# Causal attention on one core: diagonal score tiles in 32-row parts of unequal length, and every causal mask added in VectorE's maxima

## The chip, the cores and the metric

The program runs on one core of one Trainium2 chip, in one launch. The metric is device time in microseconds (us), the median of several executions. Inputs and outputs lie in HBM; the engines are TensorE (PE, whose weight loads are listed as PEld), VectorE (DVE), ScalarE (ACT), GpSimd (POOL) and SyncE (SP, which only issues DMAs here).

## The reference, cut to what matters

The input x is 8 sequences of 1024 tokens, 256 wide. The change is inside the attention of 16 heads of width 16:

```
y = layernorm(layernorm(x)) * ln_w + ln_b
q, k, v = y @ wq, y @ wk, y @ wv                  # 16 heads of 16
scores = q @ k.T / sqrt(16) + triu(-inf, k=1)     # causal, 1024 x 1024 per head
out = softmax(scores) @ v  ->  @ wo  + residuals
# then a router picks 1 of 8 experts per token, an MLP of 256 -> 512 -> 256 with gelu, and the residual
```

## The kernel before, in words

There are four stages, one after the other: projections() writes q, k and v to HBM (q and k each as three bfloat16 parts whose sum keeps float32 precision); attention(); routing(); mlp(). Only attention() changes.

attention() works on 32 groups: 8 sequences times 16 heads, four heads (GH) to a group. For each group it makes all scores twice.

**First pass (fills).** fill_buffer() (L896) computes the scores of a tile of 128 queries against all keys up to the tile's end, (tile + 1) * 128 columns, with queries on the output partitions. The 8 query tiles of 4 heads are packed into 22 fills a group (ITEMS, L601): tile 0 and tile 1 with four heads in a fill, tiles 2 and 3 with two, tiles 4 to 7 with one. Two PSUM buffers of two banks each take turns. VectorE's largest() (L870) takes the negated row maximum of each fill: for tiles 0 to 3 by one TENSOR_REDUCE for all heads of the fill (L881), for tiles 4 to 7 by one tensor_tensor_reduce per fill, which adds a table `causal` (0, and -1e30 above the diagonal in its last 128 columns) while it takes the maximum (L883). The latter shows in the profile as a CUSTOM_DVE_ANT_0 and a short DVE_READ_ACCUMULATOR2_ANT. For tiles 0 to 3 the mask is added on TensorE instead: a product of the identity with a 128x128 mask, accumulated into the last 128 columns (L918).

**Between the passes.** When all maxima of a half (512 queries) are there, GpSimd's split_max() splits them into three bfloat16 parts (L764 to L770), TensorE turns them (turn_max(), L928, "m0" and "m1" for the halves), ScalarE copies them out (L824) and a DMA puts them as three more rows under the stacked q (`qst`).

**Second pass (steps).** scores() (L932) computes the scores again with keys on the output partitions and the maxima already subtracted, in steps of up to 512 columns in three PSUM banks. ScalarE takes the exponential of a step (L835) into `pT`; GpSimd's hide() sets what lies above the diagonal to 0 (L776). weigh() (L950) multiplies by v and accumulates in the last PSUM bank, one head per 32 output partitions, in float32. Half 0 has units of 512, 384, 256 and 128 columns; half 1 has four of 512 and then 512, 384, 256, 128. The last four of each half hold the diagonal.

**Strips.** Each product is issued as four matmuls of 32 output partitions each (STRIP), for partitions 0, 32, 64 and 96. All four of a set have the same number of columns. The last of the set carries the semaphore increment (L920, L930, L948, L968).

**Order.** Each engine executes its instructions in the written order. PATTERN (L617) is the sequence of fills (F), steps (S) and weighings (W) of one group; ITEM_ORDER (L625) says which item each fill takes and STREAM (L619) which step each S takes. The fills run one group ahead (LEAD = 22): during group g the fills of group g + 1 are made, so 22 fills stand alone before the first step, and the last group has none. W runs two units behind (LAG). EARLY says after which of the 22 leading fills the first "m0" is turned. Before a fill TensorE waits until the fill two places earlier has been reduced (`drained`, L903); before a step until the step three places earlier has been copied out (`step_taken`, L941); VectorE waits on `filled` (L875), ScalarE on `step_ready` (L834) and `pv_done` (L833).

Of the kernel before, what the change touches and what calls it, by code (L numbers as in the profile page):

```python
# [13 lines left out]
P = 128  # L14
# [4 lines left out]
ALU = mybir.AluOpType  # L19
# [11 lines left out]
CH = 512  # L31
# [4 lines left out]
GH = 4  # L36
# [566 lines left out]
NI = len(ITEMS)  # L603
STACKS = 3
SB = 3
FEEDS, RESIDUALS = 6, 4
EAGER, INVERT_LAST = 4, 2


def columns(c, j):  # L610
# [3 lines left out]

PATTERN = ("FSFSSFSWSFSSWFSSSFWSFSSFWSFSSFSWSFSSWFSSFSWSSFSFSWSSFSFSWSFS"  # L617
           "SFSWSFSSFSWSFSW")
STREAM = [(0, 0, 1), (0, 1, 1), (0, 2, 1), "m1", (0, 3, 1), (1, 0, 1), (1, 1, 1), (1, 2, 1), (1, 3, 1), (2, 0,  # L619
# [4 lines left out]
OWNER = {"m0": 1, "m1": 0}  # L624
ITEM_ORDER = [0, 5, 1, 20, 4, 7, 3, 2, 13, 14, 15, 19, 21, 6, 18, 10, 12, 11, 17, 8, 16, 9]  # L625
LEAD, LAG = 22, 2
PLACE, INVERT, EARLY = 3, 2, 11


def whose(entry, group):  # L630
# [20 lines left out]
def attention(nc, psum, c, stacks, vrows, feed, tail, experts, resident, experts_in):  # L651
# [3 lines left out]
    with ExitStack() as ctx:  # L655
# [29 lines left out]
        @block.sync  # L685
        def _(sp):
            def load_v(group):
                wait(sp, v_placed, group - 1)
                src = vrows[group // 2, :, (group % 2) * GH * HD:(group % 2 + 1) * GH * HD]
                sp.dma_start(vraw[:, group % 2], src.rearrange("(t p) n -> p t n", p=P)).then_inc(v_in[group % 2], 16)  # L690

            def load_max(group, half):

                wait(sp, step_taken, NUMBER[group, "m%d" % half] + 1)
                dst = qst[KROWS:MROWS, group % STACKS, half]
                sp.dma_start(dst.rearrange("a h (t n) -> a (h t) n", n=P), mT[:, half]).then_inc(m_in[half], 16)
# [12 lines left out]
            for group in range(GROUPS):  # L709
                if not OWNER["m1"]:  # L710
                    load_max(group, 1)
                if group:
                    store(group - 1, 1)
                if group + 1 < GROUPS:
                    wait(sp, pv_done, NU * group)
                    load_v(group + 1)
                if group + 2 < GROUPS:
                    load_stack(sp, stacks, group + 2)
                if group % 2 == 0 and group:
                    load_sums(sp, tail, group // 2 - 1)  # L720
                if group % 2 and group > 1:
                    store_inverted(sp, tail, group // 2 - 1)
                if group == GROUPS - 1:
                    sp.wait_ge(pv_done, NU * group)
# [12 lines left out]
        @block.gpsimd  # L737
        def _(pool):
# [11 lines left out]

            def place(group):

                wait(pool, pv_done, NU * (group - 1))
                wait(pool, v_in[group % 2], 16 * (group // 2 + 1))
                pool.tensor_copy(vst[:, group % 2].rearrange("p t (h w) -> p (t h) w", w=VW)[:, :, 0:HD],
                                 vraw[:, group % 2].rearrange("p t (h d) -> p (t h) d", d=HD)).then_inc(v_placed, 1)

            def split_max(group, half):
# [4 lines left out]
                wait(pool, drained, group * NI + HALF_DONE[half] + 1)  # L763
# [41 lines left out]
        def _(act):  # L805
            def evacuate(group, half):

                wait(act, pv_done, NU * group + (4, NU)[half])
# [10 lines left out]
            def turned_max(group, half):  # L819

                number = NUMBER[group, "m%d" % half]
                wait(act, step_ready, number + 1)
                wait(act, m_in[half], 16 * group)
                act.activation(mT[:, half], psum[0:PARTS * GH * CT, 4 + number % SB, 0:P], ACT.Copy  # L824
                               ).then_inc(step_taken, 1)

            def exponential(group, entry):
# [2 lines left out]
                cols = columns(*UNITS[n])  # L830
                if h0 == 0:

                    wait(act, pv_done, NU * group + n - 2)  # L833
                wait(act, step_ready, number + 1)  # L834
# [34 lines left out]
        def _(dve):  # L869
            def largest(fill):  # L870
# [4 lines left out]
                wait(dve, filled, fill + 1)  # L875
# [3 lines left out]
                if tile < CT:  # L879
                    src = flat[:, 0:n * cols].rearrange("p (h n) -> p h n", h=n) if tile < 2 else src[:, :, 0:cols]  # L880
                    dve.tensor_reduce(dst, src, X, ALU.max, negate=True).then_inc(drained, 1)  # L881
                else:
                    dve.tensor_tensor_reduce(masked_row[:, buf, 0:cols], flat[:, 0:cols], causal[:, S - cols:S], -1.0, 3e38,  # L883
                                             ALU.add, ALU.min, dst).then_inc(drained, 1)

            dve.wait_ge(causal_set, 2)
            for fill in range(NI * GROUPS):
# [7 lines left out]
        def _(pe):  # L895
            def fill_buffer(fill):  # L896
# [6 lines left out]
                wait(pe, drained, fill - 1)  # L903
                cols = (tile + 1) * P
                dst = psum[:, 2 * buf:2 * buf + 2].rearrange("p b n -> p (b n)")
                for a in range(n):
# [3 lines left out]
                    for t0 in range(0, cols, 512):  # L910
                        t1 = min(cols, t0 + 512)
                        for c0 in range(0, P, STRIP):
                            mm = pe.matmul(dst[c0:c0 + STRIP, at0 + t0:at0 + t1], q[:, c0:c0 + STRIP],  # L913
                                           kst[0:KROWS, slot, h, t0:t1], start=True, stop=(t1 < cols or tile >= CT),
                                           skip_group_check=True)
                    if tile < CT:
# [3 lines left out]
                mm.then_inc(filled, 1)  # L920

            def turn_max(group, half):
                number = NUMBER[group, "m%d" % half]
# [1 line left out]
                wait(pe, step_taken, number + 1 - SB)  # L925
                flat = mparts[:, half].rearrange("p a m -> p (a m)")
                for c0 in range(0, 4 * GH * CT, STRIP):
                    mm = pe.matmul(psum[c0:c0 + STRIP, 4 + number % SB, 0:P], flat[:, c0:c0 + STRIP], identb[:, :],  # L928
                                   start=True, stop=True)
                mm.then_inc(step_ready, 1)  # L930

            def scores(group, entry):  # L932
                n, h0, nh = entry
# [7 lines left out]
                wait(pe, step_taken, number + 1 - SB)  # L941
                for a in range(nh):
                    for c0 in range(0, P, STRIP):
                        mm = pe.matmul(psum[c0:c0 + STRIP, 4 + number % SB, a * cols:(a + 1) * cols],  # L944
                                       kst[0:MROWS, slot, h0 + a, j * P + c0:j * P + c0 + STRIP],
                                       qst[0:MROWS, slot, half, h0 + a, CH - cols:CH],
                                       start=True, stop=True)
                mm.then_inc(step_ready, 1)  # L948

            def weigh(unit):  # L950

# [10 lines left out]
                else:  # L962
                    wait(pe, step_taken, NUMBER[group, LAST_STEP[n]] + 1)
                for h in range(GH):
                    mm = pe.matmul(psum[32 * h:32 * h + 32, 7, CH - cols:CH], vst[:, group % 2, j, h * VW:(h + 1) * VW],  # L965
                                   pT[:, n % 3, h, 0:cols], start=(j == 0), stop=(j == 4 * half + 3),
                                   skip_group_check=True)
                mm.then_inc(pv_done, 1)  # L968

            pe.wait_ge(pad_set, 1)  # L970
            for fill in range(LEAD):
# [608 lines left out]
```

## Time and profile before

| what | value |
|---|---|
| device time, median of 3 runs | 1549.5 us (1548.08 to 1550.52) |
| the profiled execution's own time | 1550.24 us |
| its span, first to last instruction | 1548.5 us |
| PE busy in the span | 1409.3 us (91%) |
| DVE busy | 1135.8 us (73%) |
| ACT busy | 961.6 us (62%) |
| POOL busy | 454.6 us (29%) |
| first matmul of a fill (L913), first of a step (L944) | at 226.22 us, at 251.67 us |
| end of the last weighing (L965) | at 1066.67 us |

The attention stage is from about 226 to 1067 us, and of it 226 to 252 us are the 22 leading fills. A busy share counts an engine as busy from an instruction's start to its end; matmuls of different strips and sets overlap, so for PE the share alone does not say how much more it could do. Columns of the views: a line of the instructions by line and shape gives count, busy time in us, the mean duration of one in ns, and the idle time before them with what ended it; a line of the timeline gives the start and length in us of a run of equal instructions, and in brackets the idle time ahead of it.

### The profile page before, as it was taken

Reading aid. Unit: us, or ns where it says so; the run is one execution under the profiler, and the core shown is the slowest. Engines: PE = TensorE matmul, PEld = TensorE weight load, DVE = VectorE, ACT = ScalarE, POOL = GpSimd, SP = SyncE. Lnnn points to the kernel's source line nnn. Section 1 sums busy time; section 2 is a strip of 40 time slices with the busy share of each in tenths; the row PEclk is TensorE's granted clock in tenths of the full one; section 3 lists DMA queues with packets and bytes.
Section 4 is the critical chain, followed back from the end, with each engine's and each line's share of the span. In section 5 each row is a group of like instructions: output and inputs, shape, how many; then the busy total and the mean of one; then the engine's idle time right before and its main releaser. Section 6 shows DMA issues by size and latency. Waiting matters only on the chain. (4 is left out here: it accounts for less than half of the span.)

```text
span 1548.5 us, 51241 instructions
## 1 busy us (share of the span) xinstructions
PE 1409.3 (91%) x20871; PEld 992.0 (64%) x20871; DVE 1135.8 (73%) x2416; ACT 961.6 (62%) x1884; POOL 454.6 (29%) x837
## 2 busy tenths in 40 slices
PE   4999958999999999999999999995888749999997
PEld 2666523666665675656666665652777639999996
DVE  5888838888888888888888888880688735555553
ACT  3777524778888787878888877885011125555553
POOL 3222401222232323222323232322255532222222
PEclk9999977999999999999999999998788859999999
DMA  6999695686758584847576767635576132222220
GB/s 158 281 281 286 195 213 85 158 185 139 113 88 118 85 108 82 113 78 117 89 105 96 98 95 98 98 55 185 164 242 214 56 97 74 67 70 74 69 67 27
DMA packets 212873, 194.38 MB, mean 126 GB/s; under 512 B 72861, under 2 KB 177694, under 8 KB 212512
## 3 DMA queue, kind: packets, MB, share of 16 engines
q1 hardware_dynamic: 181968, 163.66, 52.0%
q0 software_dynamic: 6528, 16.92, 3.0%
q10 hardware_dynamic: 24144, 10.52, 2.6%
q8 instruction: 167, 2.74, 0.8%
q14 instruction: 66, 0.54, 0.1%
HBM read 112.90 MB, written 78.40 MB: 124 GB/s over the span
## 5 line engine op out<-in xcount | busy, mean ns | idle before, releaser
L835 ACT ACTIVATE pT<-psum 128x512 f32<-128x512 f32 (+2 forms) x1248 | 629.9, 570 | 162.3 <-PE psum L944 153.2
L883 DVE CUSTOM_DVE_ANT_0 masked_row<-psum,causal 128x1024 bf16<-128x1024 f32 (+3 forms) x512 | 508.0, 1020 | 80.7 <-PE psum L913 74.0
L913 PE MATMUL psum<-kst,qst 96*32 96x512 bf16 (+3 forms) x6144 | 436.5, 333 | 27.4 <-POOL mparts L743 17.6
L944 PE MATMUL psum<-qst,kst 99*32 99x512 bf16 (+3 forms) x6144 | 445.8, 326 | 6.5 <-issue 4.9
L965 PE MATMUL psum<-pT,vst 128*32 128x512 f32 (+3 forms) x3072 | 338.3, 486 | 5.7 <-issue 4.8
L776 POOL TENSOR_SCALAR_AFFINE_SELECT pT<-pT 128x512 f32<-128x512 f32 x256 | 161.5, 637 | 533.6 <-ACT pT L835 533.6
L913 PEld LDWEIGHTS psum<-kst,qst 96*32 96x32 bf16 x6144 | 212.1, 97 | 136.7 <-issue 25.1
L944 PEld LDWEIGHTS psum<-qst,kst 99*32 99x32 bf16 x6144 | 190.4, 96 | 157.9 <-issue 56.8
L881 DVE TENSOR_REDUCE mneg<-psum 128x4 f32<-128x512 f32 (+2 forms) x192 | 195.5, 1045 | 50.1 <-PE psum L918 46.1
L1535 PE MATMUL psum<-hT_m,w1t 128*128 128x128 f32 x1152 | 142.5, 277 | 0.0
L1535 PEld LDWEIGHTS psum<-hT_m,w1t 128*128 128x128 f32 x1152 | 136.6, 194 | 0.1
L1548 PE MATMUL psum<-w_sb,gT 128*128 x576 | 136.3, 380 | 0.0
L1419 POOL DMA_INDIRECT out<-orow,token_m x72 | 70.9, 985 | 216.2 <-DVE orow L1464 216.2
L965 PEld LDWEIGHTS psum<-pT,vst 128*32 128x32 f32 x3072 | 103.2, 110 | 38.4 <-issue 10.1
L1496 ACT ACTIVATE gT<-pre 128x512 f32<-128x512 f32 x72 | 45.3, 629 | 128.7 <-DVE pre L1447 128.7
L568 PE MATMUL psum<-yT,wqkv 128*128 128x512 f32 x256 | 116.6, 609 | 5.2 <-DVE rest L419 2.8
L918 PE MATMUL psum<-mask,identb 128*32 128x128 bf16 x2048 | 117.8, 224 | 0.3 <-issue 0.3
L1548 PEld LDWEIGHTS psum<-w_sb,gT 128*128 128x128 f32 x576 | 103.9, 190 | 11.4 <-issue 0.3
L1447 DVE TENSOR_TENSOR pre<-psum,b1s 128x512 f32<-128x512 f32 x72 | 49.8, 692 | 56.5 <-PE psum L1535 56.5
L568 PEld LDWEIGHTS psum<-yT,wqkv 128*128 128x128 f32 x256 | 49.8, 196 | 62.9 <-issue 56.8
L1168 PE MATMUL psum<-wo_sb,aT 128*128 128x256 f32 x256 | 76.4, 466 | 15.0 <-DVE aT L1231 15.0
L1458 DVE TENSOR_TENSOR o<-psum,b2s 128x256 f32<-128x256 f32 x72 | 30.6, 425 | 75.0 <-PE psum L1548 75.0
(139 smaller groups left out, 1463.7 us busy)
## 6 DMA issues: line engine op xcount, KB each, us to landing
qst<-qparts SPq DMA_DIRECT2D x192, 128.0 KB, 6.6
kst<-kparts SPq DMA_DIRECT2D x192, 128.0 KB, 7.0
attn_dram<-oT SPq DMA_DIRECT2D x64, 256.0 KB, 7.1
qparts<-parts SPq DMA_DIRECT2D x64, 192.0 KB, 4.4
kparts<-parts SPq DMA_DIRECT2D x32, 384.0 KB, 5.4
rows_m<-dealt SPq DMA_DIRECT2D x72, 130.0 KB, 2.1
xt<-L_attn_x_in SPq DMA_DIRECT2D x16, 512.0 KB, 5.7
xz_dram<-xz SPq DMA_DIRECT2D x16, 512.0 KB, 4.2
```

Source lines behind the costliest of these rows:

```text
L568: last = pe.matmul(psum[:, m], wqkv[:, m // 2, k, (m % 2) * P:(m % 2 + 1) * P], yT[:, u, k], start=(k == 0), stop=(k == DK - 1))
L776: pool.affine_select(out=part, in_=part, compare_op=ALU.is_ge, fill=0.0, base=0, pattern=[[0, GH], [1, P]], channel_multiplier=-1).then_in ...
L835: act.activation(pT[:, n % 3, h0:h0 + nh, 0:cols], psum[:, 4 + number % SB, 0:nh * cols].rearrange("p (h n) -> p h n", h=nh), ACT.Exp, sca ...
L881: dve.tensor_reduce(dst, src, X, ALU.max, negate=True).then_inc(drained, 1)
L883: dve.tensor_tensor_reduce(masked_row[:, buf, 0:cols], flat[:, 0:cols], causal[:, S - cols:S], -1.0, 3e38, ALU.add, ALU.min, dst).then_inc ...
L913: mm = pe.matmul(dst[c0:c0 + STRIP, at0 + t0:at0 + t1], q[:, c0:c0 + STRIP], kst[0:KROWS, slot, h, t0:t1], start=True, stop=(t1 < cols or ...
L918: mm = pe.matmul(dst[c0:c0 + STRIP, at0 + cols - P:at0 + cols], identb[:, c0:c0 + STRIP], mask[:, :], start=False, stop=True, skip_group_c ...
L944: mm = pe.matmul(psum[c0:c0 + STRIP, 4 + number % SB, a * cols:(a + 1) * cols], kst[0:MROWS, slot, h0 + a, j * P + c0:j * P + c0 + STRIP], ...
L965: mm = pe.matmul(psum[32 * h:32 * h + 32, 7, CH - cols:CH], vst[:, group % 2, j, h * VW:(h + 1) * VW], pT[:, n % 3, h, 0:cols], start=(j = ...
L1168: mm = pe.matmul(psum[:, 2 * (n % 2) + t // 2, (t % 2) * D:(t % 2 + 1) * D], aT[:, n % 2, k, t * P:(t + 1) * P], c["wo"][:, k], start=(k = ...
L1535: mm = pe.matmul(psum[:, 2 + u % 2, f * P:(f + 1) * P], w1t[:, u % 2, k * FF + f * P:k * FF + (f + 1) * P], hT[:, u % 2, k], start=(k == 0 ...
L1548: mm = pe.matmul(psum[:, 4 + u % 2, 0:D], gT[:, u % 2, k], w2[:, bass.ds(e * (FK * D) + k * D, D)], start=(k == 0), stop=(k == FK - 1))
```

## The change

- fill_buffer(): in the set that holds the diagonal, the four strips compute only the columns up to their own 32 rows' end, so strips 0 to 3 are 96, 64, 32 and 0 columns shorter. The mask products (L918) are no longer issued for any tile (MASKED_FROM = 0). Every strip of the last set of a head increments `filled`.
- largest(): all tiles use the tensor_tensor_reduce with the `causal` table, one instruction per head, so 32 a group where there were 6 reduces and 16 tensor_tensor_reduces. For tiles 2 to 7 it waits for its own head only; for tiles 0 and 1 for all heads of the fill.
- scores(): in the diagonal units strip c0 leaves out its first c0 columns, so strips 0 to 3 are 0, 32, 64 and 96 columns shorter. What ScalarE and VectorE then read there is what the bank held before; the mask hides it.
- All four matmuls of a set increment the semaphores; the values waited for are multiplied by STRIPS = 4 (by heads for `drained`).
- PATTERN, ITEM_ORDER and EARLY have new values, and "m0" stands one step earlier.

```
-PATTERN = ("FSFSSFSWSFSSWFSSSFWSFSSFWSFSSFSWSFSSWFSSFSWSSFSFSWSSFSFSWSFS"
-           "SFSWSFSSFSWSFSW")
+PATTERN = ("FSSFSWSFSFSSWSFSSFWSFSSWFSSSFWSSFSFSSFSWSFSSFWSSFSFSWSSFSSFS"
+           "WSSFSFSWFSSFWSW")
-          1), (7, 3, 1), (8, 0, 1), "m0", (8, 1, 1), ...
+          1), (7, 3, 1), "m0", (8, 0, 1), (8, 1, 1), ...
-ITEM_ORDER = [0, 5, 1, 20, 4, 7, 3, 2, 13, 14, 15, 19, 21, 6, 18, 10, 12, 11, 17, 8, 16, 9]
+ITEM_ORDER = [9, 0, 2, 16, 4, 1, 20, 19, 7, 8, 11, 3, 5, 14, 17, 21, 15, 18, 10, 6, 13, 12]
-PLACE, INVERT, EARLY = 3, 2, 11
+PLACE, INVERT, EARLY = 3, 2, 16
+HEADS_OF = [ITEMS[k][2] if ITEMS[k][0] >= MASKED_FROM else 1 for k in ITEM_ORDER]
+def parts_upto(fill):
+    return fill // NI * sum(HEADS_OF) + sum(HEADS_OF[:fill % NI])
...
# largest()
+                    for a in range(n):
+                        at0 = a * cols if tile < 2 else a * 512
+                        wait(dve, filled, STRIPS * (parts_upto(fill) + (a + 1 if tile > 1 else n)))
+                        dve.tensor_tensor_reduce(masked_row[:, buf, a * cols:(a + 1) * cols], flat[:, at0:at0 + cols],
+                                                 causal[:, S - cols:S], -1.0, 3e38, ALU.add, ALU.min, dst[:, a:a + 1]
+                                                 ).then_inc(drained, 1)
...
# fill_buffer()
+                            end = t1 if t1 < cols or tile < MASKED_FROM else cols - P + c0 + STRIP
+                            mm = pe.matmul(dst[c0:c0 + STRIP, at0 + t0:at0 + end], q[:, c0:c0 + STRIP],
+                                           kst[0:KROWS, slot, h, t0:end], start=True,
+                                           stop=(t1 < cols or tile >= MASKED_FROM), skip_group_check=True)
+                            if t1 == cols and tile >= MASKED_FROM:
+                                mm.then_inc(filled, 1)
...
# scores()
+                        skip = c0 if j >= 4 * half else 0
+                        mm = pe.matmul(psum[c0:c0 + STRIP, 4 + number % SB, a * cols + skip:(a + 1) * cols],
                                        kst[0:MROWS, slot, h0 + a, j * P + c0:j * P + c0 + STRIP],
+                                       qst[0:MROWS, slot, half, h0 + a, CH - cols + skip:CH],
                                        start=True, stop=True)
-                mm.then_inc(step_ready, 1)
+                        if a == nh - 1:
+                            mm.then_inc(step_ready, 1)
```

## Rows read from the trace of the kernel before

**Rows 1.** Busy time by stretch: twenty groups, and the quickest single one.

```profile
core 0: us, PE busy (x) PEld busy (x) DVE busy (x) ACT busy (x) POOL busy (x), PEclk, DMA share, GB/s
370.40:876.70 506.30, 497.53 (x10973) 318.24 (x10968) 440.58 (x771) 414.72 (x861) 144.21 (x344) 1.00 0.65 98
...
701.50:726.10 24.60, 24.60 (x556) 16.54 (x552) 21.83 (x39) 20.74 (x45) 7.77 (x20) 1.00 0.64 101
```

**Rows 2.** TensorE's timeline, six stretches of one group: when successive sets start.

```profile
606.17 1.08 PE L965 MATMUL psum<-pT,vst 128*32 128x512 f32 x8
...
607.71 0.45 PE L913 MATMUL psum<-kst,qst 96*32 96x512 bf16 x8
607.99 0.50 PE L944 MATMUL psum<-qst,kst 99*32 99x384 bf16 x8
608.31 0.39 PE L913 MATMUL psum<-kst,qst 96*32 96x512 bf16 x4
...
611.43 0.23 PE L918 MATMUL psum<-mask,identb 128*32 128x128 bf16 x4
611.49 0.23 PE L913 MATMUL psum<-kst,qst 96*32 96x128 bf16 x4
```

**Rows 3.** Instructions by line and shape, of 370.4 to 876.7 us.

```profile
L918 PE MATMUL psum<-mask,identb 128*32 128x128 bf16 x1280 | 71.6, 220 | 0.3 <-issue 0.3
...
L883 DVE CUSTOM_DVE_ANT_0 masked_row<-psum,causal 128x640 bf16<-128x640 f32 x80 | 65.8, 822 | 28.4 <-PE psum L913 28.4
L881 DVE TENSOR_REDUCE mneg<-psum 128x2 f32<-128x1024 f32 x40 | 49.0, 1224 | 1.7 <-PE psum L918 0.2
L881 DVE TENSOR_REDUCE mneg<-psum 128x2 f32<-128x768 f32 x40 | 36.5, 954 | 3.3 <-PE psum L918 2.3
L883 DVE DVE_READ_ACCUMULATOR2_ANT mneg<- 128x1 f32 x320 | 26.7, 83 | 0.0
L881 DVE TENSOR_REDUCE mneg<-psum 128x4 f32<-128x1024 f32 x20 | 24.3, 1217 | 0.0
L881 DVE TENSOR_REDUCE mneg<-psum 128x4 f32<-128x512 f32 x20 | 13.9, 694 | 11.9 <-PE psum L918 11.9
```

**Rows 4.** Who waited for whom, of 370.4 to 876.7 us: total, times, longest.

```profile
DVE masked_row L883 <- PE psum L913: 44.8, 107, 3.1
...
DVE mneg L881 <- PE psum L918: 14.4, 31, 1.6
```

**Rows 5.** TensorE's timeline where one strip runs behind the other three.

```profile
943.81 0.39 PE L944 MATMUL psum<-qst,kst 99*32 99x512 bf16 x3
943.83 0.22 PE L918 MATMUL psum<-mask,identb 128*32 128x128 bf16 x1
...
943.95 0.22 PE L918 MATMUL psum<-mask,identb 128*32 128x128 bf16 x1
944.01 0.38 PE L944 MATMUL psum<-qst,kst 99*32 99x512 bf16 x1
```

**Rows 6.** Timeline: a fill's matmuls, then two maxima on VectorE, one behind the other.

```profile
600.47 0.44 PE L913 MATMUL psum<-kst,qst 96*32 96x512 bf16 x8
...
600.97 0.82 DVE L883 CUSTOM_DVE_ANT_0 masked_row<-psum,causal 128x640 bf16<-128x640 f32 x1 [0.28 <-PE psum L913]
601.72 0.09 DVE L883 DVE_READ_ACCUMULATOR2_ANT mneg<- 128x1 f32 x1
601.72 1.22 DVE L883 CUSTOM_DVE_ANT_0 masked_row<-psum,causal 128x1024 bf16<-128x1024 f32 x1
602.86 0.08 DVE L883 DVE_READ_ACCUMULATOR2_ANT mneg<- 128x1 f32 x1
```

**Rows 7.** GpSimd's timeline: the split of one half's maxima.

```profile
251.52 0.20 POOL L764 CAST mparts<-mneg 128x16 bf16<-128x16 f32 x1 [13.94 <-DVE mneg L883]
...
252.36 0.22 POOL L770 TENSOR_TENSOR mparts<-mrest,mparts 128x16 bf16<-128x16 f32 x1
```

**Rows 8.** Timeline at the end of the 22 leading fills.

```profile
250.86 0.30 PE L913 MATMUL psum<-kst,qst 96*32 96x128 bf16 x4 [0.77 <-DVE mneg L883]
```

More of the change, by code:

```diff
@@ L605 @@
 SB = 3
+STRIPS = P // STRIP
+MASKED_FROM = 0
 FEEDS, RESIDUALS = 6, 4
@@ L714, in _ @@
                 if group + 1 < GROUPS:
-                    wait(sp, pv_done, NU * group)
+                    wait(sp, pv_done, STRIPS * NU * group)
                     load_v(group + 1)
@@ L723, in _ @@
                 if group == GROUPS - 1:
-                    sp.wait_ge(pv_done, NU * group)
+                    sp.wait_ge(pv_done, STRIPS * NU * group)
                     sp.wait_ge(tail["rsum_out"], 16 * (PAIRS - 1))
@@ L751, in place @@
             def place(group):
-                wait(pool, pv_done, NU * (group - 1))
+                wait(pool, pv_done, STRIPS * NU * (group - 1))
                 wait(pool, v_in[group % 2], 16 * (group // 2 + 1))
@@ L762, in split_max @@
                 p1, p2, p3 = (mparts[:, half, part] for part in range(PARTS))
-                wait(pool, drained, group * NI + HALF_DONE[half] + 1)
+                wait(pool, drained, parts_upto(group * NI + HALF_DONE[half] + 1))
                 pool.tensor_copy(p1, m).then_inc(m_chain, 1)
@@ L806, in evacuate @@
             def evacuate(group, half):
-                wait(act, pv_done, NU * group + (4, NU)[half])
+                wait(act, pv_done, STRIPS * (NU * group + (4, NU)[half]))
                 wait(act, oT_out[half], 16 * group)
@@ L821, in turned_max @@
                 number = NUMBER[group, "m%d" % half]
-                wait(act, step_ready, number + 1)
+                wait(act, step_ready, STRIPS * (number + 1))
                 wait(act, m_in[half], 16 * group)
@@ L831, in exponential @@
                 if h0 == 0:
-                    wait(act, pv_done, NU * group + n - 2)
-                wait(act, step_ready, number + 1)
+                    wait(act, pv_done, STRIPS * (NU * group + n - 2))
+                wait(act, step_ready, STRIPS * (number + 1))
                 act.activation(pT[:, n % 3, h0:h0 + nh, 0:cols],
@@ L874, in largest @@
                 cols = (tile + 1) * P
-                wait(dve, filled, fill + 1)
                 src = psum[:, 2 * buf:2 * buf + 2]
@@ L878, in largest @@
                 dst = mneg[:, group % 2, tile // CT].rearrange("p (h t) -> p h t", t=CT)[:, h0:h0 + n, tile % CT]
-                if tile < CT:
+                if tile < MASKED_FROM:
+                    wait(dve, filled, STRIPS * parts_upto(fill + 1))
                     src = flat[:, 0:n * cols].rearrange("p (h n) -> p h n", h=n) if tile < 2 else src[:, :, 0:cols]
@@ L882, in largest @@
                 else:
-                    dve.tensor_tensor_reduce(masked_row[:, buf, 0:cols], flat[:, 0:cols], causal[:, S - cols:S], -1.0, 3e38,
-                                             ALU.add, ALU.min, dst).then_inc(drained, 1)
+                    for a in range(n):
[4 more added lines that the diff above has]
+                                                 ).then_inc(drained, 1)
             dve.wait_ge(causal_set, 2)
@@ L902, in fill_buffer @@
                     wait(pe, stack_in[slot], 192 * (group // STACKS + 1))
-                wait(pe, drained, fill - 1)
+                wait(pe, drained, parts_upto(fill - 1) if fill else 0)
                 cols = (tile + 1) * P
@@ L912, in fill_buffer @@
                         for c0 in range(0, P, STRIP):
[L913 to L916, printed above, removed]
+                            end = t1 if t1 < cols or tile < MASKED_FROM else cols - P + c0 + STRIP
[4 more added lines that the diff above has]
+                                mm.then_inc(filled, 1)
+                    if tile < MASKED_FROM:
                         for c0 in range(0, P, STRIP):
@@ L919, in fill_buffer @@
                                            mask[:, :], start=False, stop=True, skip_group_check=True)
-                mm.then_inc(filled, 1)
+                            if a == n - 1:
+                                mm.then_inc(filled, 1)
             def turn_max(group, half):
@@ L927, in turn_max @@
                 for c0 in range(0, 4 * GH * CT, STRIP):
-                    mm = pe.matmul(psum[c0:c0 + STRIP, 4 + number % SB, 0:P], flat[:, c0:c0 + STRIP], identb[:, :],
-                                   start=True, stop=True)
-                mm.then_inc(step_ready, 1)
+                    pe.matmul(psum[c0:c0 + STRIP, 4 + number % SB, 0:P], flat[:, c0:c0 + STRIP], identb[:, :],
+                              start=True, stop=True).then_inc(step_ready, STRIPS * STRIP // (4 * GH * CT))
             def scores(group, entry):
@@ L943, in scores @@
                     for c0 in range(0, P, STRIP):
-                        mm = pe.matmul(psum[c0:c0 + STRIP, 4 + number % SB, a * cols:(a + 1) * cols],
+                        skip = c0 if j >= 4 * half else 0
+                        mm = pe.matmul(psum[c0:c0 + STRIP, 4 + number % SB, a * cols + skip:(a + 1) * cols],
                                        kst[0:MROWS, slot, h0 + a, j * P + c0:j * P + c0 + STRIP],
-                                       qst[0:MROWS, slot, half, h0 + a, CH - cols:CH],
+                                       qst[0:MROWS, slot, half, h0 + a, CH - cols + skip:CH],
                                        start=True, stop=True)
-                mm.then_inc(step_ready, 1)
+                        if a == nh - 1:
+                            mm.then_inc(step_ready, 1)
             def weigh(unit):
@@ L964, in weigh @@
                 for h in range(GH):
[L965 to L968, printed above, removed]
+                    pe.matmul(psum[32 * h:32 * h + 32, 7, CH - cols:CH], vst[:, group % 2, j, h * VW:(h + 1) * VW],
+                              pT[:, n % 3, h, 0:cols], start=(j == 0), stop=(j == 4 * half + 3),
+                              skip_group_check=True).then_inc(pv_done, 1)
             pe.wait_ge(pad_set, 1)
```

2 rows, old and new, of the table STREAM are left out of this document.

## The prediction, made before the changed kernel was run

> **What bounds the kernel now.** I read the busy time by stretch first, then the instructions by line and shape, then the timelines of TensorE and VectorE, then the waits. Only the attention stage changes, and of it the 31 group iterations that hold both passes. A group has 16 head tiles with a mask product of four matmuls, 64 in all; 1280 of them stand between 370.4 and 876.7 us [rows 3], so that stretch is 20 groups of 506.3 / 20 = 25.3 us. The reader is to see three things there.
>
> TensorE is the bound: it is busy 497.5 of 506.3 us at full granted clock (2.4 GHz), and in the quickest group 24.60 of 24.60 us [rows 1]. Is that streaming or only overlap? From 607.71 to 608.31 us two sets of 512 and 128 columns and two of 384, 1408 columns, start in 0.60 us [rows 2], 0.426 ns a column. A group has 4 x 128 x (1 + ... + 8) = 18,432 columns in the first pass and as many in the second, 15.7 us together; the masks are 16 sets that start 0.06 us after each other [rows 2], 0.9 us; the rest of the 24.6 us is weighing, whose 512-column units are 8 matmuls in 1.08 us [rows 2]. I take TensorE's own work as 24.5 us a group, which leaves 0.8 us of stalls.
>
> VectorE is second: 440.6 / 20 = 22.0 us busy a group [rows 1]; it waited 44.8 + 14.4 us for fills [rows 4], 3.0 us a group. ScalarE has 414.7 / 20 = 20.7 us. GpSimd has 7.2 us and bounds nothing.
>
> **The mask products go.** 16 sets x 0.057 us (between 0.06 by the starts in [rows 2] and 71.6 / 20 / 64 = 0.056 by their busy time spread over the matmuls [rows 3]) = 0.9 us a group off the bounding engine, with nothing beside them to hide in. Term: -0.9 us.
>
> **Unequal parts.** In a diagonal set the strips drop 96, 64, 32 and 0 columns in the first pass and 0, 32, 64 and 96 in the second. Does a set cost its longest strip or its mean? The trace has no unequal sets, but it has strips that ran apart: at 943.81 us three strips are already in the next step (L944, x3) while the fourth starts a mask product at 943.83 and another at 943.95, and comes to its own L944 only at 944.01 [rows 5]. So each strip has its own place in the work, at least 0.20 us apart, and matmuls start and end out of the written order. Then what counts is each strip's total. A group has 32 diagonal sets in either pass, and over a pair of them every strip drops 96 columns: 32 x 96 x 0.426 ns = 1.31 us. Below, it is 0 if sets are held together. I take 1.0: where no diagonal step stands (units 4 to 7 of half 1, 16 of 41 steps) the fills push the fourth strip back by 0.04 us a set, past the 0.20 us that the trace shows, and each wait of TensorE closes the strips up again. Term: -1.0 us (0 to -1.31).
>
> The Trainium skill speaks against this term: "TensorE: Matmul & The Clock Gate", section "Part 3: Packing small matmuls", says that matmuls start and end strictly in program order, also across tiles of the array. By that rule a short strip could not start the next set ahead of the long one for long, and the term would be near 0; the row at 943.81 us disagrees, and the measurement decides.
>
> **VectorE's maxima.** Six reduces a group go: busy (49.0 + 36.5 + 24.3 + 13.9) / 20 = 6.2 us [rows 3]; from start to start one takes about 0.08 us less than its busy time, as a maximum of 1024 columns does (1.22 us, but the next comes after 602.86 - 601.72 = 1.14) [rows 6], so 5.7 us. Sixteen maxima of 128 to 512 columns come. No short one is in the trace; 640 columns take 601.72 - 600.97 = 0.75 us and 1024 take 1.14 [rows 6], so 1.02 ns a column and 0.10 us fixed: 0.23, 0.36, 0.49 and 0.62 us, 1.70 us for one head and 6.8 us for four. VectorE grows by 1.1 us a group. That is the low end; if short ones hide neither their tail nor the read of the accumulator (0.822 - 0.75 and 0.083 us [rows 3, 6]), it is 1.1 + 16 x 0.155 = 3.6 us. I take 1.1, because the read starts in the same 0.01 us as the next maximum [rows 6]. So VectorE stands at 23.1 us by busy time. Of that, a tail and an accumulator read (0.155 us) are seen alone only where it then waits, 107 + 31 times in 20 groups [rows 4], 1.0 us a group; if it never waits it needs 22.0 - 1.0 + 1.1 = 22.1 us.
>
> That puts VectorE (22.1) beside TensorE (24.5 - 0.9 - 1.0 = 22.6). What was covered by 3.0 us of waiting now has 1.8 us in a period of 23.9, with only two fill buffers between the engines. I charge 0.4 us of new TensorE stalls for it, between 0 and the whole 1.1. Waiting per head instead of per fill starts VectorE earlier on four fills a group; I count that inside these bounds. Term: +0.4 us.
>
> **Moved steps.** "m1" now stands after two fills instead of three. Behind it on TensorE wait all later fills, steps and weighings. Its input is the split of the last fill's maxima, 251.52 to 252.36 + 0.22 = 1.06 us on GpSimd [rows 7]. If TensorE is on VectorE's heels, the second fill starts when that last maximum is out, and until the turn it has a fill of four 128-column sets, a step and a weighing of 256 columns: 4 x 0.055 + 0.22 + 0.43 = 0.87 us; before it had a fill of two 512-column sets with masks, two steps, a fill of four 256-column sets with masks and a step, about 1.9 us. So the turn can stall by 0.2 to 0.3 us where there was none, or not at all where VectorE is ahead. Term: +0.1 us (0 to 0.3). "m0" has three fills between its last maximum and its turn, some 3 us against 1.06: nothing. Its DMA on SP is needed a quarter of a group later: nothing. In the 22 leading fills TensorE waited 0.77 us for VectorE [rows 8], so VectorE sets their pace; it gets 1.1 us more and TensorE hands over earlier: 0, between -1 and +1 us once.
>
> **Four increments for one.** They are part of the matmuls and take no slot. A consumer now starts on the last of four. Today the hop from the fill's end (600.47 + 0.44 = 600.91) to VectorE's start (600.97) is 0.06 us [rows 6]. I take 0 for the others; the bound above is 3 x 0.06 = 0.18 us a signal.
>
> The Trainium skill has a rule here too: "TensorE: Matmul & The Clock Gate", section "The cost: per-tile semaphore tail", fits 26.3 ns to each further increment, because they are written one after another. By it a signal is 79 ns later (an estimate from that page), and if all 22 fills of a group lay on VectorE's chain, as in rival C, a group would take 23.1 + 22 x 0.079 = 24.8 us and the kernel 1536; no row of this trace shows four increments for one set.
>
> **Sum.** -0.9 - 1.0 + 0.4 + 0.1 = -1.4 us a group, 25.3 to 23.9; x 31 = -43.4 us. The profiled execution took 1550.24 us (its span 1548.5 and 1.7 around it), 0.7 above the median of 1549.5. 1550.2 - 43.4 = 1506.8, less 0.7: 1506 us.
>
> **Rivals.**
> - A, the parts bring nothing: a set ends with its longest strip, as the skill's order rule would have it. Only the masks go: -0.9 + 0.2 (VectorE is less near) + 0.1 = -0.6 x 31 = -19: 1531, between 1521 and 1541. For it: no unequal set is in the trace. Against it: [rows 5].
> - B, the order fits better than I charge: -0.9 - 1.31 and no new stall, -2.2 x 31 = -68: 1482, down to 1470 if stalls shrink by 0.4 as well. For it: the quickest group has no stall at all [rows 1]. Against it: VectorE needs 22.1 us by itself.
> - C, slower: VectorE sets the pace, because every fill's signal comes late on it. It has 23.1 us busy; each 0.01 us on a signal adds 0.22 us over 22 fills. It decides from (25.3 - 23.1) / 22 = 0.10 us a signal on; at the bound of 0.18 us a group takes 27.1 us, 31 x 1.8 = 56 us more: 1605. For it: the fills alternate with VectorE through two buffers. Against it: the hop of one signal is 0.06 us in all.
> - D, no change: VectorE's whole growth (1.1) and the turn's stall (0.3) both land on TensorE and the parts bring a half (-0.6): -0.9 - 0.6 + 1.4 = -0.1 x 31 = -3: 1546.
>
> **How the numbers follow.** Forecast (1492 to 1520) 57%, A 20%, B 12%, C 7%, D 4%. The range 1482 to 1539 holds the forecast, nearly all of A and half of B; it leaves out C, D and the far half of B. Runs of this kernel tell 0.2%, some 3 us, from no change. Faster by more: 57 + 20 + 12 = 89%; within: D, 4%; slower: C, 7%.
>
> **What would show it.** No L918; some 484 instead of 548 matmuls a group. Right on the parts: 128-column sets that start less than 0.055 us after each other on average, strips that start up to 0.2 us apart, and a TensorE busy time near 22.6 us a group. Right on VectorE: 0.23 us from start to start for a 128-column maximum and 0.62 for 512. Wrong: a group above 24.7 us (A), VectorE above 96% busy in a group of over 25.3 (C), an L928 that waits for L770 by more than 0.3 us each group, or any change outside the attention stage.

## The result: 1530 us, and the profile after

The changed kernel takes 1530.35 us (median of 4, 1527.07 to 1539.82) against 1549.3 us; the ratio is 0.9887 [0.9854, 0.9921]. Run again beside two variants (e13) it stands at 0.9869 [0.9837, 0.9901]. So it is faster by 18 to 20 us, where 43 were forecast. The profiled execution is the longest of the four (1539.82 us, span 1538.1), so its trace shows only 10 of them; the sizes below are taken from ratios, the mechanisms from traces.

Twenty groups of the changed kernel, busy time by stretch (columns as in [rows 1]):

```profile
367.80:869.70 501.90, 481.00 (x9685) 273.12 (x9680) 450.24 (x1291) 407.80 (x862) 143.98 (x340) 1.00 0.65 99
```

A group takes 25.1 us there (25.3 before [rows 1]). The 64 mask matmuls a group are gone, and so are the columns of the parts: 24.5 - 0.9 - 1.3 leaves 22.3 us to stream. But TensorE is idle now: 481.0 of 501.9 us busy, where it was 497.5 of 506.3. With the prediction's own measure, 0.8 us a group did not stream before and 25.1 - 22.3 = 2.8 us do not now. VectorE has grown by 0.5 us to 22.5 us a group. Who waited for whom in that stretch (total, times, longest; PEld is a weight load that waits, which can happen while matmuls still run, and PE is TensorE without a matmul; "issue" means that the profile shows nothing that was waited for):

```profile
ACT pT L846 <- PE psum L964: 85.5, 147, 2.4
...
PEld psum L964 <- ACT pT L846: 64.6, 245, 1.3
PEld psum L930 <- DVE mneg L898: 50.7, 127, 2.2
DVE masked_row L898 <- PE psum L930: 46.6, 70, 2.8
...
PEld psum L948 <- issue: 12.0, 40, 0.4
PE psum L964 <- issue: 9.4, 7, 2.3
...
PE psum L930 <- DVE mneg L898: 6.1, 29, 1.3
...
PE psum L930 <- issue: 4.1, 4, 1.5
```

The same view of before, 370.4 to 876.7 us, has:

```profile
PEld psum L944 <- ACT pT L835: 24.7, 86, 1.2
...
PEld psum L913 <- DVE mneg L881: 9.9, 39, 0.3
PEld psum L913 <- DVE mneg L883: 7.3, 29, 0.4
...
PE psum L913 <- DVE mneg L883: 0.2, 1, 0.2
```

VectorE still waits 46.6 us for fills (59.2 in [rows 4]), while TensorE's weight loads wait about three times as long for VectorE (50.7 us against 17.2) and for ScalarE (64.6 against 24.7). Most of that passes while earlier matmuls still run. TensorE itself stands idle for 20.9 us: 6.1 us for VectorE (0.2 before), and 13.5 us (9.4 + 4.1) in stops in which it waits for nothing that the profile shows; the last section is on the long ones.

VectorE's maxima by width (count, busy, mean ns), to set beside [rows 3]:

```profile
L898 DVE CUSTOM_DVE_ANT_0 masked_row<-psum,causal 128x640 bf16<-128x640 f32 x80 | 65.4, 823 | 19.1 <-PE psum L930 18.9
L898 DVE DVE_READ_ACCUMULATOR2_ANT mneg<- 128x1 f32 x640 | 53.4, 83 | 0.0
L898 DVE CUSTOM_DVE_ANT_0 masked_row<-psum,causal 128x512 bf16<-128x512 f32 x80 | 51.9, 686 | 0.0
...
L898 DVE CUSTOM_DVE_ANT_0 masked_row<-psum,causal 128x128 bf16<-128x128 f32 x80 | 18.5, 287 | 2.5
```

And one fill of tile 0 in the changed kernel, four heads of 128 columns, on TensorE and VectorE; the first two lines are a step, and the end of the fill ahead of it:

```profile
433.06 0.37 PE L964 MATMUL psum<-qst,kst 99*32 99x480 bf16 x3
433.11 0.18 PE L930 MATMUL psum<-kst,qst 96*32 96x32 bf16 x1
...
433.45 0.34 PE L930 MATMUL psum<-kst,qst 96*32 96x128 bf16 x13
...
433.62 0.22 PE L930 MATMUL psum<-kst,qst 96*32 96x128 bf16 x2
...
433.65 0.18 PE L930 MATMUL psum<-kst,qst 96*32 96x32 bf16 x1
...
434.20 0.08 DVE L898 DVE_READ_ACCUMULATOR2_ANT mneg<- 128x1 f32 x1
...
434.42 0.29 DVE L898 CUSTOM_DVE_ANT_0 masked_row<-psum,causal 128x128 bf16<-128x128 f32 x1
...
434.63 0.08 DVE L898 DVE_READ_ACCUMULATOR2_ANT mneg<- 128x1 f32 x1
434.63 0.28 DVE L898 CUSTOM_DVE_ANT_0 masked_row<-psum,causal 128x128 bf16<-128x128 f32 x1
```

The last of its sixteen matmuls starts at 433.65 us, and all have ended by 433.84. VectorE could go on at 434.20, when it reads the accumulator of the maximum before, and yet starts only at 434.42, because the increments of `filled` are still arriving. The trace has the time of each:

```
filled += 1 at: 433.881 433.916 433.950 433.984 434.018 434.052 434.086 434.121
                434.155 434.189 434.223 434.257 434.291 434.326 434.360 434.394
```

Sixteen increments, each 34 ns after the one before; none closer. In all of the profiled execution no two increments of `filled`, and none of `step_ready`, are nearer than 34 ns; those of a weighing (float32) are 42 to 43 ns apart at least. Before the change the one increment of a fill or a step came a median of 30 ns after the end of its matmul. For the 512-column step whose matmuls start at 617.92 to 617.97 us the fourth increment comes at 618.415, 67 ns after the last matmul's end. And increments queue behind those of earlier sets, whatever semaphore they go to: the step behind the burst above has ended its matmuls by 434.05 us, and its four increments come at 434.428 to 434.531, the first 34 ns after the burst's last.

### The profile page after: what moved, and what is told of

Read it like the earlier page. It is cut to its first block and busy times, and to the rows that moved or that the text cites. A ratio compares the mean times of both kernels' runs of the same rounds, so it can differ in the third digit from the quotient of the medians.

```text
span 1538.1 us, 47978 instructions
## 1 busy us (share of the span) xinstructions
PE 1382.8 (90%) x18823; PEld 921.5 (60%) x18823; DVE 1151.7 (75%) x3248; ACT 951.1 (62%) x1884; POOL 455.0 (30%) x837
## 5 line engine op out<-in xcount | busy, mean ns | idle before, releaser
L898 DVE CUSTOM_DVE_ANT_0 masked_row<-psum,causal 128x640 bf16<-128x640 f32 (+7 forms) x1024 | 713.4, 753 | 104.3 <-PE psum L930 95.8
L846 ACT ACTIVATE pT<-psum 128x512 f32<-128x512 f32 (+2 forms) x1248 | 619.4, 580 | 153.1 <-PE psum L964 139.4
L964 PE MATMUL psum<-qst,kst 99*32 99x512 bf16 (+15 forms) x6144 | 441.4, 316 | 16.3 <-issue 11.7
L930 PE MATMUL psum<-kst,qst 96*32 96x512 bf16 (+13 forms) x6144 | 399.2, 320 | 36.0 <-POOL mparts L754 18.2
L964 PEld LDWEIGHTS psum<-qst,kst 99*32 99x32 bf16 x6144 | 186.3, 95 | 207.3 <-ACT pT L846 111.0
L930 PEld LDWEIGHTS psum<-kst,qst 96*32 96x32 bf16 x6144 | 170.0, 97 | 157.7 <-DVE mneg L898 91.7
L986 PEld LDWEIGHTS psum<-pT,vst 128*32 128x32 f32 x3072 | 110.0, 110 | 20.8 <-ACT oT L821 4.9
L898 DVE DVE_READ_ACCUMULATOR2_ANT mneg<- 128x1 f32 x1024 | 85.3, 83 | 0.0
L1141 POOL DMA_INDIRECT dealt<-rows,slot x64 | 67.9, 1061 | 56.6 <-DVE slot L1332 41.4
```

What stands on the lines that cost most here:

```text
L846: act.activation(pT[:, n % 3, h0:h0 + nh, 0:cols], psum[:, 4 + number % SB, 0:nh * cols].rearrange("p (h n) -> p h n", h=nh), ACT.Exp, sca ...
L898: dve.tensor_tensor_reduce(masked_row[:, buf, a * cols:(a + 1) * cols], flat[:, at0:at0 + cols], causal[:, S - cols:S], -1.0, 3e38, ALU.ad ...
L930: mm = pe.matmul(dst[c0:c0 + STRIP, at0 + t0:at0 + end], q[:, c0:c0 + STRIP], kst[0:KROWS, slot, h, t0:end], start=True, stop=(t1 < cols o ...
L1141: pool.indirect_dma_start(out=dealt[:, :], out_offset=bass.IndirectOffsetOnAxis(ap=slot[:, n % RU, t:t + 1].bitcast(U32), axis=0), in_=row ...
```

## The experiments

Ratios are to the kernel before, on the same chip. 0.01 is 15.5 us, or 0.50 us in each of the 31 groups.

| run | increments a set | parts | order | ratio |
|---|---|---|---|---|
| changed kernel, e13 | 4 | unequal | new | 0.9887 [0.9854, 0.9921], 0.9869 [0.9837, 0.9901] |
| e1 | 1 | equal | new | 0.9902 [0.9873, 0.9932] |
| e2 | 4 | equal | new | 1.0004 [0.9979, 1.0030] |
| e6 | 4 in fills | equal | new | 0.9950 [0.9927, 0.9974] |
| e12 | 4 in steps | equal | new | 0.9924 [0.9898, 0.9951] |
| e9 | 1 | equal | before's | 0.9965 [0.9938, 0.9992] |
| e4 | 4 | unequal | before's | 0.9993 [0.9964, 1.0023] |
| e5 | 1 | all 48 shorter | new | 0.9768 [0.9705, 0.9830] |
| e16 | 1 | all 48 shorter | before's | 0.9881 [0.9837, 0.9925] |
| e11 | 1 | all 48 shorter, VectorE and ScalarE lighter | new | 0.9705 [0.9678, 0.9733] |
| e7 | 4 | unequal, VectorE lighter | new | 0.9838 [0.9808, 0.9868] |
| e8 | 4 | unequal, ScalarE lighter | new | 0.9856 [0.9829, 0.9882] |
| e3 | 4, fewer in tiles 0, 1 | unequal | new | 0.9883 [0.9832, 0.9934] |
| e10, e14 | as e3, 1 a weighing | unequal | new | 0.9848 [0.9810, 0.9886], 0.9851 [0.9813, 0.9888] |
| e15 | as e14, fewer in tiles 2, 3 | unequal | new | 0.9842 [0.9810, 0.9875] |

**e1 and e2: are the increments the cost?** e1 takes the parts back and the extra increments with them; e2 takes back the parts alone.

```
-    end = t1 if t1 < cols or tile < MASKED_FROM else cols - P + c0 + STRIP     # e1, e2
+    end = t1
...
-    skip = c0 if j >= 4 * half else 0                                          # e1, e2
+    skip = 0
...
-    if t1 == cols and tile >= MASKED_FROM: mm.then_inc(filled, 1)              # e1, and so
+    if t1 == cols and c0 + STRIP == P: mm.then_inc(filled, 1)                  # for the others
```

> The changed kernel with equal 32-row parts in both passes and one increment for a set of four matmuls (on the last strip, as before the change); masks in VectorE's maxima, one instruction per head and the new order stay. Theory 1 (the four increments of a set land 34 ns apart and make every signal late): 1512 to 1524, faster than the changed kernel (1530) though TensorE has up to 1.3 us a group more. Theory 2 (VectorE's longer work and the two fill buffers give TensorE's gain back as waits): 1530 to 1545, as the changed kernel or slower. Theory 3 (unequal parts bring nothing, the rest went as predicted): 1527 to 1533.

> The changed kernel with equal parts in both passes, four increments kept. Theory 1: slower than the kernel with one increment by 15 us or more, and slower than the changed kernel by what the parts bring (10 to 30 us): 1540 to 1560. Theory 2: the same as with one increment, 1530 to 1545. Theory 3: the same as the changed kernel, 1527 to 1533.

Measured 0.9902 and 1.0004. The two kernels differ in the increments alone: the three extra ones cost 1.0% (0.4% either way), 16 us, 0.5 us a group. So theory 1 holds in kind. Its number for e1 (1512 to 1524) was too low: e1 is only as fast as the changed kernel, because the parts that it gives up are worth about as much as the increments cost (e2 against the changed kernel: 1.2 to 1.4%, 18 to 21 us). That the result equals "parts bring nothing" is the sum of these two. What the increments do to the waits, total, times and longest over 502 us, first e1, then e2:

```profile
PEld psum L965 <- ACT pT L846: 68.7, 240, 1.3
DVE masked_row L898 <- PE psum L930: 43.0, 76, 2.1
PEld psum L930 <- DVE mneg L898: 30.7, 92, 0.5
```

```profile
PEld psum L964 <- ACT pT L846: 67.1, 227, 1.5
DVE masked_row L898 <- PE psum L930: 45.5, 87, 1.8
PEld psum L930 <- DVE mneg L898: 36.6, 98, 0.6
```

With one increment TensorE's weight loads wait 6 us less for VectorE, and as long for ScalarE. The changed kernel's 50.7 us for VectorE is therefore mostly not the increments' doing; e5 below, with one increment and shorter strips, has 51.5. It goes with the columns that TensorE is spared.

**e6 and e12: on whose side?** Four increments only in the fills, and only in steps and turns.

> Equal parts, four increments in the fills alone, one in steps, turns and weighings. If the late signals cost on VectorE's side (fills): as with four everywhere, 0.998 to 1.003 of before. If they cost on ScalarE's side (steps): as with one everywhere, 0.987 to 0.993. If both: 0.994 to 0.997.

> Equal parts, four increments in steps and turns alone, one in fills and weighings. With four in fills alone the kernel stood at 0.995, with one everywhere at 0.990, with four everywhere at 1.000. If steps carry the other half: 0.994 to 0.997. If the weighings do: 0.988 to 0.992.

0.9950 and 0.9924 against 0.9902 with one everywhere: about 0.5% for the fills (0.4% either way), so about half of it is VectorE's hand-over. The steps have 0.2% (within its interval), which leaves 0.3% for the weighings or for all together; how the other half divides is not resolved.

**e3, e10, e14, e15: thin the increments where that is possible.** The fills of tiles 0 and 1 signal with their last head alone (e3); besides, a weighing signals once, as before the change (e10, and again as e14); besides, tiles 2 and 3 signal with their last head alone (e15).

```
-    wait(dve, filled, STRIPS * (parts_upto(fill) + (a + 1 if tile > 1 else n)))
+    wait(dve, filled, STRIPS * (signals_upto(fill) + (a + 1 if tile > 1 else 1)))      # e3
...
-    if t1 == cols and tile >= MASKED_FROM:
+    if t1 == cols and (tile > 1 or a == n - 1):                                        # e3
...
-        pe.matmul(psum[32 * h:32 * h + 32, 7, ...).then_inc(pv_done, 1)                # e10
+        mm = pe.matmul(psum[32 * h:32 * h + 32, 7, ...)
+    mm.then_inc(pv_done, 1)
```

> The changed kernel, but in the fills of tiles 0 and 1 only the last of the four heads increments (4 increments in place of 16; VectorE waits for all four heads there anyway). Theory 1: 0.4 to 0.5 us less on at least the tile 0 fill of each group, so 5 to 14 us faster than the changed kernel: 1516 to 1525. Theories 2 and 3: the same, 1527 to 1533.

> The changed kernel with increments thinned where parts are equal or nobody waits for the single one: one for a weighing (4 before), and for tiles 0 and 1 only the last head's four. 36 + 24 of some 336 increments a group go. If increments queue behind each other across all of TensorE's work: 0.978 to 0.985 of before, better than the changed kernel's 0.989. If only the increments of the fill or step waited for count: 0.985 to 0.990.

> The changed kernel itself once more, to stand beside the two that thin its increments on one chip. All theories: 0.985 to 0.991 of before.

> The changed kernel with one increment for a weighing and, in tiles 0 and 1, the last head's four alone, once more. If queued increments cost the changed kernel time: 0.981 to 0.986, 4 to 8 us faster than the changed kernel beside it. If the earlier 0.985 was scatter: the same as the changed kernel.

> As the kernel with thinned increments, and tiles 2 and 3 signal with their last head alone as well (16 increments a group less, but VectorE starts on four fills about 0.2 us later). If the queue of increments counts more than the early start: 0.978 to 0.984. If the early start counts more: 0.985 to 0.990.

In e3 the wait on tile 0 is gone; the same fill, where VectorE goes on in the same 0.01 us:

```profile
430.66 0.18 PE L938 MATMUL psum<-kst,qst 96*32 96x32 bf16 x1
...
431.21 0.08 DVE L906 DVE_READ_ACCUMULATOR2_ANT mneg<- 128x1 f32 x1
431.21 0.28 DVE L906 CUSTOM_DVE_ANT_0 masked_row<-psum,causal 128x128 bf16<-128x128 f32 x1
```

But 0.2 us in one fill of 22 does not show in the time (0.9883, as the changed kernel, where 5 to 14 us less were expected). Why is not shown: VectorE may make it up elsewhere, and the interval is 8 us either way. With the weighings thinned too it is 0.985 twice, and 0.984 in e15. All three intervals overlap the changed kernel's (0.987 beside them), so a gain of 3 to 6 us is likely and not shown. e15 has the lowest ratio of the versions that compute all that the reference asks; e10 and e14 lie within its interval.

**e9 and e4: the masks and the order.** e9 has before's order, equal parts and one increment: only the masks moved. e4 is the changed kernel in before's order (pattern, items, "m0", EARLY).

> The order of before, equal parts, one increment per set; only the mask products are gone and all masks are in VectorE's maxima, one instruction per head. If the masks pay as the prediction's terms say (-0.9 + 0.4 us a group): 0.990 to 0.994 of before. If VectorE's growth eats them without a new order: 0.997 to 1.003.

> The changed kernel with the order of before (pattern, item order, place of m0, early turn). Theory 1: within 8 us of the changed kernel. Theory 2: the order decides how TensorE and VectorE meet, so it differs by more than 10 us, and slower: 1540 to 1560. Theory 3: within 5 us.

Moving the masks alone brings 0.35%, 5 us, 0.17 us a group instead of 0.5 (-0.9 + 0.4); it fell between the two cases. The new order brings 0.6% with equal parts and one increment (e9 to e1) and 1.1 to 1.2% in the changed kernel (e4, as theory 2 had it). Without it the whole change is worth nothing.

**e5 and e16: what are the parts worth when no signal is late?** All four strips of a diagonal set are 48 columns shorter, the mean of the unequal parts.

```
+    end = t1 if t1 < cols else t1 - 48
+    skip = 48 if j >= 4 * half else 0
```

> One increment per set and, in place of unequal parts, all four strips of a diagonal set 48 columns shorter in both passes, the mean of the unequal parts; so some scores above and below the diagonal are left out. It shows what the parts are worth to TensorE when no signal is late. TensorE paces the group: 32 x 96 x 0.426 ns = 1.3 us a group less than the kernel with equal parts and one increment (0.990 of before), so 0.962 to 0.968. ScalarE or VectorE pace it by now: 0.980 to 0.990.

> One increment, all strips of a diagonal set 48 columns shorter, in the order of before (some scores left out). With equal parts that order gave 0.9965. If the half of TensorE's 1.3 us a group that did not arrive is lost to the waits of any order: 0.980 to 0.986, as much less as with the new order (0.990 to 0.977). If the new order is what lets the parts pay: 0.990 to 0.996.

0.9768, between the two cases: 1.3% less than e1 (0.7% either way), 21 us, 0.67 of the 1.3 us a group. The unequal parts brought 1.2 to 1.4% (0.4% either way, e2 to the changed kernel, with four increments). So, as closely as these intervals tell, unequal parts are worth as much as equally short ones: a set costs the mean of its strips. The fall to half has another cause. With before's order it is 0.8% (0.5% either way, e16 against e9), between the two cases: the new order seems to let more arrive, and neither lets all.

Are short sets too short to stream at full pace? No. The sixteen matmuls of a tile 0 fill, in e1 and in e5:

```profile
436.77 0.41 PE L930 MATMUL psum<-kst,qst 96*32 96x128 bf16 x16
```

```profile
425.67 0.33 PE L930 MATMUL psum<-kst,qst 96*32 96x80 bf16 x16
```

By their starts in the traces, the sets of 128 columns follow each other there every 56 ns on average, those of 80 every 36. Over the 31 groups of these two traces a group falls from 25.25 to 24.67 us, 18 us in all, where the columns are worth 41. Of the 23 us that are missing, 8 are more idle time of TensorE: 5 of them in stops without a visible wait ("issue", 10.8 to 16.2 us), and only 0.7 (9.9 to 10.6 us) in waits for VectorE or ScalarE. The other 15 lie in time that is counted as busy, in which weight loads wait longer for VectorE:

```profile
PEld psum L930 <- DVE mneg L898: 51.5, 127, 0.6
```

This is e5 over 500 us, to set beside 30.7 in e1.

**e7, e8, e11: is VectorE or ScalarE the new bound?**

```
+    r = cols // 2 if 0 < tile < 4 else cols        # e7, e11: the maximum reads r columns
...
+    r = 384 if group and 4 <= n < 8 else cols      # e8, e11: the exponential takes r columns
```

> The changed kernel, but the maxima of tiles 1 to 3 read only the first half of their columns, so VectorE has 2.4 us a group less; part of the maxima is left out. If VectorE's growth is what TensorE now waits for: 1 to 2 us a group, 0.955 to 0.975 of before. If not: as the changed kernel, 0.984 to 0.991.

> The changed kernel, but from the second group on the exponentials of the four full units of half 1 take 384 of 512 columns, so ScalarE has 16 x 0.107 = 1.7 us a group less; the rest of those weights is left stale. If TensorE now waits for ScalarE's step banks: 0.5 to 1.5 us a group, 0.960 to 0.980 of before. If not: 0.984 to 0.991.

> One increment, all strips of a diagonal set 48 columns shorter (0.977 of before by itself), and VectorE 2.4 us and ScalarE 1.7 us a group lighter at once (parts of scores, maxima and exponentials left out). If TensorE's new waits come from these two engines together: 1 us a group or more, 0.945 to 0.957. If they come from the order, the banks and other things: 0.965 to 0.975.

By the traces VectorE is busy 1.9 us a group less in e7 (2.4 were meant) and ScalarE 1.3 us less in e8 (1.7 were meant). The first gives 0.5% or less (0.25 us a group), the second 0.3% (inside the interval); both together, on e5, 0.6% (0.7% either way). Of 3.2 us taken off two engines some 0.3 arrive, where 1 us or more would have shown that these two are the cause. Neither paces the group. In e11 the waits are still there, with both engines lighter (over 500 us):

```profile
ACT pT L847 <- PE psum L967: 80.1, 132, 2.4
DVE masked_row L900 <- PE psum L932: 64.5, 115, 2.7
...
PEld psum L967 <- ACT pT L847: 55.5, 201, 1.1
PEld psum L932 <- DVE mneg L900: 31.1, 96, 0.6
```

Three engines each wait for another at a fixed written order, with two fill buffers and three step banks. That only about half of the time taken from TensorE arrives is shown (e5, e16). Of the 23 us that do not arrive in e5, 8 are seen as idle time; that the rest is lost in these hand-overs is argued, not shown. That the number of banks is why was not tried, as PSUM has no bank left.

## Why the prediction was wrong, step by step

The forecast was 43 us and 18 to 20 came. Two terms explain the gap: the four increments, taken as nothing, cost 16 us, and the unequal parts, taken as 31 us, brought 18 to 21. Masks, maxima and new order together brought 15 us where 12 were forecast. The range of 1482 to 1539 holds the result only because it took in rival A.

- **What bounds the kernel**: right for the kernel before. But a group with 0.8 us of stalls was read as TensorE's alone. Two engines at 22.0 and 20.7 us of 25.3 stood close behind, and of what leaves TensorE about half or less arrives: 0.67 of 1.3 us in e5, 0.17 of 0.9 with the masks alone and 0.49 with masks and new order (e9, e1).
- **Mask products and VectorE's maxima** (-0.9 and +0.4): -0.17 us in before's order, -0.49 us in the new one (e9, e1); the forecast of -0.4 with the turn's +0.1 lay inside. The maxima were priced right: 434.42 to 434.63 is 0.21 us from start to start for 128 columns (0.23 forecast), 0.61 by the trace's median for 512 (0.62). The read of the accumulator hides beside the next maximum, as [rows 6] had it. That VectorE's busy time grew by 0.5 and not by 1.1 us fits its fewer waits: 70 instead of 138 in 20 groups, at 0.155 us each, are 0.5 us (an estimate).
- **Unequal parts** (-1.0 us): this term was mis-sized. The mechanism is right: strips run apart, as [rows 5] showed and the timeline at 433.06 us shows again, where three strips are in the next step before the fourth starts its last matmul of the fill at 433.11; and their mean counts (unequal parts are worth as much as equally shorter ones). So TensorE's matmuls do not all start in the written order. The rule of strict order (the Trainium skill, "TensorE: Matmul & The Clock Gate", section "Part 3: Packing small matmuls") does not hold for these strips. The term measured -0.6 to -0.7 us. What the prediction took off 1.31 for, waits that close the strips up and a strip that is pushed back, is not what took the rest, since strips of one length lose as much (its 41 steps are 39 and two turns).
- **Four increments** ("I take 0"): the step that failed most. They cost 0.5 us a group, 16 us in all (e1, e2, with equal parts; no run has unequal parts and one increment). The bound from one hop, 0.18 us, held for a single set; what it left out is that increments wait for each other, 34 ns each, so that a burst of sixteen takes 0.51 us (433.881 to 434.394) and delays whatever signal comes behind it. The Trainium skill, "TensorE: Matmul & The Clock Gate", section "The cost: per-tile semaphore tail", says that they are written one after another, at 26.3 ns; the trace agrees in kind and has 34. The prediction quoted it beside its sum, which stayed at nothing.
- **New stalls from VectorE** (+0.4, at most 1.1): TensorE's idle time for VectorE is 6.1 us in 20 groups, 0.3 us a group, inside the term's bounds. But the columns freed and the time gained differ by 2.8 - 0.8 = 2.0 us a group in the profiled stretch. The weight loads wait for ScalarE longer than for VectorE, and there are the stops without a visible wait, neither of which the prediction named; neither engine is the cause by itself (e7, e8).
- **Moved steps** (+0.1): the turns' weight loads wait 12.0 us in 20 groups, 0.3 us a turn and 0.6 a group, with 0.9 us before. But it is not the stall that was forecast. In none of the 40 turns did the split hold them up: it had ended 0.5 to 1.2 us before the weights were loaded (at 433.81 for the turn at 434.43), and a matmul was still running each time. So no run shows the term. The order as a whole, counted only through that stall, is worth -0.3 to -0.6 us a group (e9 to e1; e4 to the changed kernel).
- **Rivals**: A's time came true (1531), and its sign, a group above 24.7 us (25.1), but by luck, with a wrong reason: the parts pay 18 to 21 us and the increments take 16. C's mechanism, late signals, is a true one, at a price that does not make VectorE the bound. One path from the kernel before to the changed one, by measured ratios: masks -5 (e9), new order -10 (e1), increments +16 (e2), parts -18, together -17 us. It adds up by its making and is no check; another path prices the order higher (e4).

## What to carry to other kernels

Count the increments as work of their own (16 us here): where every tile of a packed matmul set signals, let only those signal for which a consumer waits, and look in the trace at the hop from the last matmul to the consumer's start. When the engine that bounds a kernel is freed and two others stand close behind it, do not expect all of it (here about half arrived), and search the order again before judging the change (here the order alone was 10 to 19 us). Before a longer wait is put down to one part of a change, look for it in the runs without that part: the weight loads waited as long for VectorE with one increment (e5) as with four. When a measured time equals a rival's, test its mechanism all the same: two errors may have cancelled.

## What the runs showed of the hardware that was not expected

TensorE stops now and then for 0.6 to 2.8 us with nothing that it waits for in the profile. One such stop in the changed kernel, on TensorE's timeline; the brackets have the idle time:

```profile
373.29 0.39 PE L964 MATMUL psum<-qst,kst 99*32 99x512 bf16 x3
375.97 0.35 PE L964 MATMUL psum<-qst,kst 99*32 99x416 bf16 x1 [2.29 <-issue]
```

In the traces of the eighteen runs there are 189 such stops of over 0.6 us between 260 and 1030 us, 6 to 18 us in each. All of them end 1.2 to 2.0 us after a packet of 16,384 bytes on the queue that the profile's page lists as "instruction" has landed (here it started at 372.60 us and took 1.68), while such packets come about every 6.5 us. So these are waits for code, as far as times alone can say; no run changed the amount of code to test it. They are 10.7 us in the kernel before and 18.2 us in the profiled execution of the changed one, which may be part of why it is the longest of its runs; the changed kernel's second trace (e13) has 12.6. Their sum is also larger where TensorE has less to stream: the six traces with strips of full length have 6 to 13 us (mean 9), the twelve with shorter strips 10 to 18 (mean 14). So some 5 of the 20 us that the parts did not bring may have gone there.
